# Eight x buffers instead of four, and the tap-line copies as twelve pieces on the sync engine's queue

## The chip, the cores and the metric

The kernel runs on the 8 cores of one Trainium2 chip. Each core runs the same program on its own data: four videos, two cores to a video, each core with four of its eight frames. No core waits for another. The time is device microseconds (us) of the slowest core. The engines of a core are TensorE (PE, with its weight loads PEld), VectorE (DVE), ScalarE (ACT), GpSimd (POOL) and SyncE (SP, which here only issues DMAs). The granted clock is the share of TensorE's full 2.4 GHz that the chip allows; it has the two levels 1.0 (2.4 GHz) and 0.5 (1.2 GHz).

## What is computed

The input is 32 frames of 56 x 56 positions and 96 channels. Two layers of a MetaFormer block are applied. Cut to what matters:

```python
# layer 0: token mixing by convolution
x = x + L0_conv(ln_c(x))        # project to q, context, gates; two depthwise convolutions over
                                # space (3x3, 5x5) and two over time (3, 5), each gated;
                                # out = (q * mod_space * mod_time) @ w_proj
x = x + L0_ffn(ln_t(x))         # 96 -> 384 -> 96, fp8 products, fp16 sums, relu
# layer 1
v = ln_c(x)
x = x + (conv5x5_depthwise(v) * alpha + bias) * v + v
x = x + L1_ffn(ln_t(x))
```

## The kernel before

A core holds its positions as 28 row pairs (R = 28, each of POS = 112 positions). The work has five stages, one after the other on every engine.

**Stage A**, 29 turns (`turns(R, 0, 1, turn)` and the like). For each row pair n: SP loads the x block of all eight frames (`load_x`, 112 x 768 fp32, 336 KB) into one of four slots of `a_x`; VectorE takes statistics (`bn_a`, line 289); ScalarE takes the square root (line 298); VectorE the reciprocal (303); POOL scales the block in place (311); PE transposes it (488) and makes the context (504), q (495) and the time context (513); ScalarE and VectorE carry the results out of PSUM. q goes to DRAM scratch by SP (`store_q`), from the two buffers of `a_q`. Load n waits for `a_tr`, the transposes of block n - 4, since it takes their slot. Order on VectorE in turn k: reciprocal k + 2, `s_out` k - 1, statistics k + 3, `t_out` k - 1. Order on SP in turn k: `load_x(k + 4)`, `store_q(k - 1)`, then small loads. ScalarE's copy of q (line 757) waits for the store of two blocks before.

**Stage B**, 48 pairs of channels. The spatial convolutions are products with band matrices, four channels to a band: `b_w0` (3x3, 4 x 228 columns) and `b_w1` (5x5, 4 x 340 columns), three buffers each (`BANDS = 3`). SP loads them (`load_w0`, `load_w1`, through `load_band`, line 359) when the products of the band three before are done (`b_s1`, `b_s2`); POOL zeroes what crosses the edge of a row (`cut_edges`, line 320), both bands of q at turn 2q - 4, and PE multiplies (550, 551, 567). VectorE and POOL do the gating.

**Stage C** finishes the convolution block and the first FFN in 28 pipelined turns; **stage G** is layer 1's convolution (bands `g_w`, five buffers, `load_gw`, also through `load_band`); **stage F** is the second FFN and the output.

The bands come from DRAM. A band row is a shifted window of one line of taps. The kernel first writes 16 copies of each line (`copies`, `COPIES = 16`) from the input `strips`, for the three kinds 0 (3x3), 1 (5x5) and 2 (layer 1): 96 channels times PITCH (228, 340, 340) numbers, plus an end piece of 448. `copy_strips(kind, r)` writes eight of the 16 lines of one kind, whole, in one DMA from ScalarE's queue: kinds 0 and 1 in turns 5, 8, 11 and 14 of stage A, kind 2 in turns 6 and 12 of stage B. SP waits for the copies of kinds 0 and 1 in turn `BANDS_FROM = 22` of stage A, ahead of the first three band loads, and for those of kind 2 ahead of stage C.

Of the kernel before, what the change touches and what calls it, by code (L numbers as in the profile page):

```python
# [31 lines left out]
POS = 2 * W  # L32
# [16 lines left out]
QUADS = C // 4  # L49
# [5 lines left out]
KINDS = ((3, 2 * POS), (5, 3 * POS), (5, 3 * POS))  # L55
STRIP = 3 * POS + 2 * W
PITCH = (2 * POS + 4, 3 * POS + 4, 3 * POS + 4)
LINE = tuple(C * p + STRIP for p in PITCH)
COPIES = 16
EDGE = 4  # L60
BANDS = 3
G_BANDS = 5
# [3 lines left out]
def metaformer(nc, x, strips, frame_taps, weights, ffn_weights_in, constants, out):  # L66
    q_dram = nc.dram_tensor("q_scratch", (R, C, HALF), F32).ap()
    copies = [nc.dram_tensor(f"strip_copies{i}", (COPIES, LINE[i]), F32).ap() for i in range(len(KINDS))]

# [18 lines left out]
    wh = w_all[:, WIDTHS[2]:WIDTHS[3]]  # L88
    consts = place("consts", [TP, TP + OWNP + TPOS + EDGE], F32)
    ident, tmean, lanes = consts[:, 0:TP], consts[:, TP:TP + OWNP], consts[:, TP + OWNP:TP + OWNP + TPOS]  # L90
# [40 lines left out]


    cursor[0] = bands_end
    XBUF = 4
    a_x = place("a_x", [POS, XBUF, T, C], F32)
    a_xT = place("a_xT", [C + 1, 2, HALF], F32)
    a_xB = place("a_xB", [C + 1, 2, TT * TP], F32)
# [36 lines left out]
    with ExitStack() as ctx:  # L174
        def sem(name):
            return ctx.enter_context(nc.semaphore(name))
# [19 lines left out]

        s_load_a, s_load_f, s_const_in = sem("w_loaded"), sem("ffn_w_loaded"), sem("consts_loaded")
        s_gate_in, s_tmix_in = sem("gate_scale_loaded"), sem("tmix_loaded")
        s_copied = [sem(f"strips_copied{i}") for i in range(len(KINDS))]
        s_id, s_cw, s_centred = sem("identities_made"), sem("w_centred_mm"), sem("w_centred")  # L200
        s_const, s_bias1 = sem("constants_set"), sem("gate_bias1_set")
        s_wT, s_quant, s_b8, s_bq = sem("w_transposed"), sem("w_quantised"), sem("b_fp8"), sem("b_quantised")
# [13 lines left out]

        a_x_in = [sem(f"a_x_in{u}") for u in range(XBUF)]
        a_tr = sem("a_transposed")
# [96 lines left out]
        x_row = lambda n: spat[:, OWN * n:OWN * n + OWN, 0:C]  # L315
        a_slot = lambda n: a_x[:, n % XBUF]

        def cut_edges(w, blocks):
            cols = w[:, :, W - 2:W - 2 + W * blocks].rearrange("p c (k n) -> p c k n", n=W)[:, :, :, 0:EDGE]
            return nc.gpsimd.tensor_tensor(cols, cols, edges[:].unsqueeze(1).unsqueeze(1).to_broadcast([POS, 4, blocks, EDGE]), ALU.mult)  # L320

# [19 lines left out]
        @block.sync  # L341
        def _(sp):
            def load_x(n):

                if 2 * (n - XBUF) + 2 > 0:
                    sp.wait_ge(a_tr, 2 * (n - XBUF) + 2)
                sp.dma_start(a_slot(n), x[n]).then_inc(a_x_in[n % XBUF], 16)

            def store_q(n):
                sp.wait_ge(a_q_out, n + 1)  # L350
                sp.dma_start(q_dram[n], a_q[:, n % 2, :]).then_inc(a_q_stored[n % 2], 16)

            def load_band(dst, kind, q, done):

                rows, run = POS // COPIES, 3 * PITCH[kind] + (2 * POS if kind == 0 else 3 * POS)
                line = copies[kind]
                src = bass.AP(tensor=line.tensor, offset=line.offset + POS + POS - 1 + 4 * q * PITCH[kind],
                              ap=[[LINE[kind] - rows, COPIES], [-1, rows], [1, run]])
                sp.dma_start(dst.rearrange("p c n -> p (c n)")[:, 0:run], src).then_inc(done, 16)

            def load_w0(q):
                if 2 * (q - BANDS) + 2 > 0:
                    sp.wait_ge(b_s1, 2 * (q - BANDS) + 2)
                load_band(b_w0[:, q % BANDS], 0, q, b_w0_in[q % BANDS])

            def load_w1(q):
                if 2 * (q - BANDS) + 2 > 0:
                    sp.wait_ge(b_s2, 2 * (q - BANDS) + 2)
                load_band(b_w1[:, q % BANDS], 1, q, b_w1_in[q % BANDS])

            def load_bands(q):
                load_w0(q)
                load_w1(q)

            def load_gw(i):
                if i - G_BANDS + 1 > 0:
                    sp.wait_ge(g_mm, i - G_BANDS + 1)
                load_band(g_w[:, i % G_BANDS], 2, i, g_w_in[i % G_BANDS])

            def load_q(n):  # L380

                if n - 1 > 0:
                    sp.wait_ge(c_qm_done, n - 1)
                sp.dma_start(c_q[:, n % 2, :], q_dram[n]).then_inc(c_q_in[n % 2], 16)

            def load_res(n):
                if n - 1 > 0:
                    sp.wait_ge(c_out, n - 1)
                sp.dma_start(c_x[:, n % 2], x[n][:, 0:OWN]).then_inc(c_x_in[n % 2], 16)

            def store_out(n):
                sp.wait_ge(sF[1].out, n + 1)
                sp.dma_start(out[n], x_row(n)).then_inc(f_stored, 16)


            load_x(0)
            sp.dma_start(consts[:], constants).then_inc(s_const_in, 16)
            sp.dma_start(w_all[:], weights).then_inc(s_load_a, 16)
            load_x(1)
            load_x(2)  # L400
            load_x(3)
            for l in range(2):
                sp.dma_start(p_ffn[:, l], ffn_weights_in[l][:, 0:FFN_COLS]).then_inc(s_load_f, 16)

            def load_tmix(t):

                reach = frame_taps.shape[1]
                src = bass.AP(tensor=frame_taps.tensor, offset=(T - 1 - t) * C, ap=[[0, TPOS], [reach * C, 2], [1, T * C]])
                sp.dma_start(tmix[TPOS * t:TPOS * t + TPOS].rearrange("p i t c -> p i (t c)"), src).then_inc(s_tmix_in, 16)

            def turn(k, a):
                a(load_x, k + 4)
                a(store_q, k - 1)
                if k == 2:
                    with nc.allow_non_contiguous_dma(reason="two numbers to a partition, once"):
                        sp.dma_start(gate_in[:], ffn_weights_in[0][:, FFN_COLS:]).then_inc(s_gate_in, 16)
                if 4 <= k < 4 + T:
                    load_tmix(k - 4)
                if k == BANDS_FROM:

                    sp.wait_ge(s_quant, 4)
                    sp.wait_ge(s_bq, 4)
                    sp.wait_ge(s_copied[0], 32)
                    sp.wait_ge(s_copied[1], 32)
                if BANDS_FROM <= k < BANDS_FROM + BANDS:
                    load_bands(k - BANDS_FROM)
            turns(R, 0, 1, turn)

            for q in range(BANDS, QUADS):
                load_bands(q)  # L430

            after_B(sp)
            for u in range(2):
                sp.wait_ge(a_q_stored[u], 16 * (R // 2))

            sp.wait_ge(s_copied[2], 32)

            def turn(k, c):
                c(load_q, k)
                c(load_res, k)  # L440

                if 2 < k <= 2 + G_BANDS:
                    load_gw(k - 3)
            turns(R, 0, 0, turn)

            for i in range(G_BANDS, QUADS):
                load_gw(i)
            for n in range(R):
                store_out(n)
            sp.wait_ge(f_stored, 16 * R)  # L450
# [263 lines left out]
        def _(act):  # L714
# [6 lines left out]
                nc.scalar.activation(w1q[l][:], ps[0:C, A_W[0], 0:HID], ACT.Copy, saturate=False).then_inc(s_quant, 1)  # L721
                nc.scalar.activation(w2q[l][:], ps[:, A_W[1], 0:HB * C].rearrange("p (m c) -> p m c", m=HB), ACT.Copy, saturate=False).then_inc(s_quant, 1)

            def copy_strips(kind, r):

                half = COPIES // 2
                back = POS * r if kind == 0 else 0
                dst = copies[kind][half * r:half * r + half, POS:LINE[kind]]
                src = strips[kind:kind + 1, 0:LINE[kind] - POS].to_broadcast([half, LINE[kind] - POS])
                dst = bass.AP(tensor=dst.tensor, offset=dst.offset - back, ap=dst.ap)  # L730
                act.dma_start(dst, src).then_inc(s_copied[kind], 16)

            def sd_a(n):
                norm_sd(act, nA, n, eps_c, T)

# [23 lines left out]
            def turn(k, a):  # L759
                a(sd_a, k + 2)  # L760
                a(xT_a, k)
                a(xB_a, k, 0)
                a(xB_a, k, 1)
                a(q_out, k - 1)
                if k in (4, 7):
                    ffn_weights((k - 1) // 3 - 1)
                if k in (5, 8, 11, 14):
                    copy_strips(*divmod((k - 5) // 3, 2))
            turns(R, 2, 1, turn)

            nc.scalar.activation(table_warm[:, 1:2], ones[:], ACT.Gelu)
# [49 lines left out]
                nc.scalar.activation(ps[:, B_TM[p % 2], 0:NT], ps[:, B_TM[p % 2], 0:NT], ACT.Gelu).then_inc(b_g3t, 1)  # L821

            def turn(k, b):
                if k in (6, 12):
                    copy_strips(2, k // 6 - 1)
                b(stage_s, k + 3)
                b(gelu_s1, k + 2)
                b(gelu_t2, k + 1)
                b(stage_t, k + 3)
                if k == -3:  # L830
                    pack_gates()
                b(gelu_t1, k + 2)
                b(gelu_s2, k + 1)
                b(gelu_t3, k)
# [528 lines left out]
```

## Time and profile before

| | |
|---|---|
| median of 3 runs | 672.54 us (670.28 to 674.18) |
| profiled execution | 672.64 us, of it the span of the slowest core (6) 670.8 us |
| spans of the 8 cores | 651.8 to 670.8 us |
| busy, core 6 | PE 91%, DVE 80%, ACT 66%, POOL 59% of the span |
| DMA | 76.35 MB, mean 114 GB/s |

The span runs from a core's first to its last instruction; the time of the execution is a little longer. The page and, unless a view names another core, the answers are of core 6, the slowest. In rows of a timeline the brackets give how long the engine sat idle before the instruction, and what ended that. In rows of stretches come the length, then busy time (and instructions) of PE, PEld, DVE, ACT and POOL, then granted clock, DMA share, GB/s.

### The profile page before, as it was taken

What the parts mean: (1) busy time and instruction counts of PE and PEld (TensorE: products, weight loads), DVE (VectorE), ACT (ScalarE), POOL (GpSimd) and SP (SyncE); (2) the same over time, 40 slices, a digit from 0 to 9 for tenths busy, and PEclk for the clock granted to TensorE, in tenths of its full rate; (3) what the DMA queues carried; (4) which work ended last, traced back from release to release, by engine and by line L of the source; (5) the groups of instructions that cost most, each with busy time, mean ns of one, the idle gap of its engine ahead of it and who ended that gap; (6) DMA issues with size and microseconds to landing.
All of it is one profiled execution on the core that took longest, in us unless ns stands there. A gap on an engine that the chain in (4) does not pass through costs nothing. (4 is left out here: it accounts for less than half of the span.)

```text
span 670.8 us, 14831 instructions; the slowest of 8 cores (651.8 to 670.8 us)
## 1 busy us (share of the span) xinstructions
PE 608.6 (91%) x5028; PEld 507.8 (76%) x5028; DVE 538.7 (80%) x1468; ACT 444.1 (66%) x850; POOL 392.5 (59%) x455
## 2 busy tenths in 40 slices
PE   4999899999999999999989999999968997777885
PEld 4888788889888888888867777777758997344453
DVE  3757436649999999999996999999973666999995
ACT  3655335568777777777735898888752222788895
POOL 5333223326888888888842588888887673022235
PEclk9999759999999999999999999999959999566555
DMA  6476524814656444444105722222104992012223
GB/s 170 133 198 192 200 63 124 241 56 118 185 146 191 122 124 123 123 122 122 38 18 152 204 70 73 75 63 77 39 1 114 240 265 75 1 41 53 52 53 93
DMA packets 36968, 76.35 MB, mean 114 GB/s; under 512 B 16314, under 2 KB 24954, under 8 KB 36766
## 3 DMA queue, kind: packets, MB, share of 16 engines
q1 hardware_dynamic: 36718, 69.76, 38.8%
q10 hardware_dynamic: 176, 5.64, 2.3%
q8 instruction: 42, 0.69, 0.4%
q14 instruction: 32, 0.26, 0.1%
HBM read 65.75 MB, written 15.28 MB: 121 GB/s over the span
## 5 line engine op out<-in xcount | busy, mean ns | idle before, releaser
L1253 POOL TENSOR_TENSOR spat<-spat,f_y 112x384 f32<-112x384 f32 x56 | 54.0, 964 | 79.2 <-DVE f_y L1101 79.2
L311 POOL TENSOR_TENSOR a_x<-a_x,st_rstd 112x768 f32<-112x768 f32 x28 | 41.2, 1471 | 87.2 <-DVE st_rstd L303 87.2
L637 PEld LDWEIGHTS ps<-w2q,f_h 128*128 128x128 fp8e5 x672 | 44.0, 119 | 52.8 <-issue 31.3
L861 ACT ACTIVATE f_h<-ps 128x1344 f16<-128x1344 f32 x56 | 72.2, 1289 | 7.6 <-DVE f_h L1086 6.3
L637 PE MATMUL ps<-w2q,f_h 128*128 128x96 fp8e5 x672 | 51.4, 244 | 21.2 <-ACT f_y L875 16.5
L1201 POOL TENSOR_TENSOR p1t<-g1t,tgate 64x392 f32<-64x392 f32 x48 | 48.7, 1016 | 32.3 <-DVE acct L1028 20.6
L513 PEld LDWEIGHTS ps<-w_all,a_xB 97*128 97x128 f32 x392 | 53.0, 208 | 18.2 <-issue 18.2
L567 PE MATMUL ps<-g1s,b_w 112*112 112x108 f32 (+1 forms) x576 | 65.7, 264 | 0.7 <-DVE spat L1017 0.7
L567 PEld LDWEIGHTS ps<-g1s,b_w 112*112 112x112 f32 x576 | 61.6, 177 | 5.7 <-issue 5.7
L567 PE MATMUL ps<-g_x,g_w 112*112 112x108 f32 (+1 forms) x576 | 57.7, 263 | 2.8 <-POOL g_x L1283 2.0
L567 PEld LDWEIGHTS ps<-g_x,g_w 112*112 112x112 f32 x576 | 57.2, 178 | 3.3 <-issue 3.1
L628 PE MATMUL ps<-f_xT,w1q 96*128 96x448 fp8e5 x168 | 56.4, 457 | 1.8 <-ACT f_h L861 1.3
L1077 DVE TENSOR_SCALAR f_h<-f_h,b1q 128x448 f16<-128x448 f16 x168 | 55.4, 384 | 2.9 <-ACT f_h L861 2.9
L513 PE MATMUL ps<-w_all,a_xB 97*128 97x99 f32 x392 | 52.5, 290 | 4.1 <-DVE second L955 4.1
L298 ACT ACTIVATE st_rstd<-stats,cols 112x4 f32<-112x4 f32 (+1 forms) x112 | 30.9, 294 | 37.5 <-DVE stats L289 37.5
L289 DVE BATCH_NORM_STATS2 stats<-spat 112x6 f32<-112x192 f32 x168 | 51.5, 348 | 1.8 <-POOL spat L1253 0.8
L1034 DVE TENSOR_TENSOR second<-acct,ps 64x196 f32<-64x196 f32 x96 | 49.5, 515 | 0.7
L1211 POOL TENSOR_TENSOR p2t<-g2t,tgate 64x392 f32<-64x392 f32 x48 | 48.7, 1015 | 0.0
L908 ACT ACTIVATE ps<-ps,cols,gate_in 112x448 f32<-112x448 f32 x24 | 16.7, 697 | 46.0 <-PE ps L567 46.0
L955 DVE COPY second<-ps 128x396 f32<-128x396 f32 (+1 forms) x56 | 28.3, 515 | 21.4 <-PE ps L513 19.8
L789 ACT ACTIVATE b_tx<-second 128x392 f32<-128x392 f32 x48 | 44.6, 929 | 0.0
L289 DVE BATCH_NORM_STATS2 stats<-a_x 112x6 f32<-112x192 f32 x112 | 32.1, 348 | 14.5 <-DMA a_x<-in_x 14.4
(118 smaller groups left out, 1676.0 us busy)
## 6 DMA issues: line engine op xcount, KB each, us to landing
b_w<-strip_copies SPq DMA_DIRECT2D x24, 593.2 KB, 5.0
g_w<-strip_copies SPq DMA_DIRECT2D x24, 593.2 KB, 7.0
b_w<-strip_copies SPq DMA_DIRECT2D x24, 397.2 KB, 5.0
a_x<-in_x SPq DMA_DIRECT2D x28, 336.0 KB, 3.6
q_scratch<-a_q SPq DMA_DIRECT2D x28, 168.0 KB, 3.4
c_q<-q_scratch SPq DMA_DIRECT2D x28, 168.0 KB, 2.3
c_x<-in_x SPq DMA_DIRECT2D x28, 168.0 KB, 2.3
y<-spat SPq DMA_DIRECT2D x28, 168.0 KB, 2.7
```

The costliest lines, as they stand in the source:

```text
L289: op = nc.vector.bn_stats(stats[:, s.slot + n % s.depth, i, :], src[:, 2 * i:2 * i + 2, :].rearrange("p t c -> p c t"))
L513: mm = nc.tensor.matmul(ps[:, A_T[h], CG * (b - lo):CG * (b - lo) + CG], a_xB[:, n % 2, TP * b:TP * b + TP], wft[:, :], start=True, stop=True)
L567: mm = nc.tensor.matmul(o[:, lo:hi], w[:, POS * (1 - off):POS * (2 - off)], rhs[:, lo + off * OWN:hi + off * OWN], start=(i == 0), stop=(i ...
L628: mm = nc.tensor.matmul(ps[:, f_bank(l, n) + m, 0:HALF], w1q[l][:, 128 * m:128 * m + 128], f_xT[:, n % DEPTH, :], start=True, stop=True)
L637: mm = nc.tensor.matmul(ps[:, F_Y, C * j:C * j + C], f_h8[:, n % 2, HALF * m + POS * j:HALF * m + POS * j + 128], w2q[l][:, m, :], start=( ...
L789: nc.scalar.activation(b_tx[:, p % 2], t_block_cols(p, TP), ACT.Copy).then_inc(b_tx_in, 1)
L861: nc.scalar.activation(f_h16[:, n % 2], ps[:, f_bank(l, n):f_bank(l, n) + HB, 0:HALF], ACT.Copy).then_inc(sF[l].h16, 1)
L1034: op = nc.vector.tensor_tensor(temp[0:OWNP, :, 2 * p + g], acct[0:OWNP, p % 2, g], ps[OWNP * g:OWNP * g + OWNP, B_TM[p % 2], 0:NT], ALU.add)
L1077: op = nc.vector.tensor_scalar(f_h16[:, n % 2, m, :], f_h16[:, n % 2, m, :], b1q[l][:, m:m + 1], 0.0, ALU.add, ALU.max)
L1201: nc.gpsimd.tensor_tensor(p1t[0:OWNP, p % 2], g1t[0:OWNP, p % 2], both(tgate[0:OWNP, 0]), ALU.mult).then_inc(b_p1t, 1)
L1211: nc.gpsimd.tensor_tensor(p2t[0:OWNP, p % 2], g2t[0:OWNP, p % 2], both(tgate[0:OWNP, 1]), ALU.mult).then_inc(b_p2t, 1)
L1253: nc.gpsimd.tensor_tensor(x_row(n), x_row(n), f_y[:, n % DEPTH], ALU.add).then_inc(sF[l].out, 1)
```

## The change

`a_x` has eight slots, so load n waits for the transposes of block n - 8; four more blocks are loaded before the first turn. `copy_strips` and its calls on ScalarE go. In their place `copy_piece(kind, j)` copies 24 channels of a kind to all 16 lines in one DMA on SP's queue, four pieces to a kind, each with a semaphore of its own. Pieces (0, 0) and (1, 0) are issued in turns 12 and 14 of stage A; the other ten between band loads of stage B: kinds 0 and 1 ahead of the bands 3, 5 and 7, kind 2 ahead of the bands 9, 12, 15 and 18. Every band load first waits for its piece; the waits for whole kinds go.

```diff
--- before.py
+++ after.py
@@ -57,6 +57,7 @@
 PITCH = (2 * POS + 4, 3 * POS + 4, 3 * POS + 4)
 LINE = tuple(C * p + STRIP for p in PITCH)
 COPIES = 16
+PIECE = 6
 EDGE = 4
 BANDS = 3
 G_BANDS = 5
@@ -131,7 +132,7 @@
 
 
     cursor[0] = bands_end
-    XBUF = 4
+    XBUF = 8
     a_x = place("a_x", [POS, XBUF, T, C], F32)
     a_xT = place("a_xT", [C + 1, 2, HALF], F32)
     a_xB = place("a_xB", [C + 1, 2, TT * TP], F32)
@@ -196,7 +197,7 @@
 
         s_load_a, s_load_f, s_const_in = sem("w_loaded"), sem("ffn_w_loaded"), sem("consts_loaded")
         s_gate_in, s_tmix_in = sem("gate_scale_loaded"), sem("tmix_loaded")
-        s_copied = [sem(f"strips_copied{i}") for i in range(len(KINDS))]
+        s_copied = [[sem(f"strips{i}_copied{j}") for j in range(QUADS // PIECE)] for i in range(len(KINDS))]
         s_id, s_cw, s_centred = sem("identities_made"), sem("w_centred_mm"), sem("w_centred")
         s_const, s_bias1 = sem("constants_set"), sem("gate_bias1_set")
         s_wT, s_quant, s_b8, s_bq = sem("w_transposed"), sem("w_quantised"), sem("b_fp8"), sem("b_quantised")
@@ -350,8 +351,18 @@
                 sp.wait_ge(a_q_out, n + 1)
                 sp.dma_start(q_dram[n], a_q[:, n % 2, :]).then_inc(a_q_stored[n % 2], 16)
 
+            def copy_piece(kind, j):
+
+                pitch, line = PITCH[kind], LINE[kind]
+                lo, hi = (4 * PIECE * j * pitch + 2 * POS if j else POS), 4 * PIECE * (j + 1) * pitch + 2 * POS
+                half, back = COPIES // 2, POS if kind == 0 else 0
+                dst = bass.AP(tensor=copies[kind].tensor, offset=copies[kind].offset + lo, ap=[[half * line, 2], [line, half], [1, hi - lo]])
+                src = bass.AP(tensor=strips.tensor, offset=strips.offset + kind * max(LINE) + lo - POS, ap=[[back, 2], [0, half], [1, hi - lo]])
+                sp.dma_start(dst, src).then_inc(s_copied[kind][j], 16)
+
             def load_band(dst, kind, q, done):
 
+                sp.wait_ge(s_copied[kind][q // PIECE], 16)
                 rows, run = POS // COPIES, 3 * PITCH[kind] + (2 * POS if kind == 0 else 3 * POS)
                 line = copies[kind]
                 src = bass.AP(tensor=line.tensor, offset=line.offset + POS + POS - 1 + 4 * q * PITCH[kind],
@@ -401,6 +412,8 @@
             load_x(3)
             for l in range(2):
                 sp.dma_start(p_ffn[:, l], ffn_weights_in[l][:, 0:FFN_COLS]).then_inc(s_load_f, 16)
+            for n in range(4, XBUF):
+                load_x(n)
 
             def load_tmix(t):
 
@@ -409,31 +422,34 @@
                 sp.dma_start(tmix[TPOS * t:TPOS * t + TPOS].rearrange("p i t c -> p i (t c)"), src).then_inc(s_tmix_in, 16)
 
             def turn(k, a):
-                a(load_x, k + 4)
+                a(load_x, k + XBUF)
                 a(store_q, k - 1)
                 if k == 2:
                     with nc.allow_non_contiguous_dma(reason="two numbers to a partition, once"):
                         sp.dma_start(gate_in[:], ffn_weights_in[0][:, FFN_COLS:]).then_inc(s_gate_in, 16)
                 if 4 <= k < 4 + T:
                     load_tmix(k - 4)
+                if k in (12, 14):
+                    copy_piece(k // 2 - 6, 0)
                 if k == BANDS_FROM:
 
                     sp.wait_ge(s_quant, 4)
                     sp.wait_ge(s_bq, 4)
-                    sp.wait_ge(s_copied[0], 32)
-                    sp.wait_ge(s_copied[1], 32)
                 if BANDS_FROM <= k < BANDS_FROM + BANDS:
                     load_bands(k - BANDS_FROM)
             turns(R, 0, 1, turn)
 
             for q in range(BANDS, QUADS):
+                if q % 2 == 1 and q // 2 <= 3:
+                    copy_piece(0, q // 2)
+                    copy_piece(1, q // 2)
+                if q in (9, 12, 15, 18):
+                    copy_piece(2, q // 3 - 3)
                 load_bands(q)
 
             after_B(sp)
             for u in range(2):
                 sp.wait_ge(a_q_stored[u], 16 * (R // 2))
-
-            sp.wait_ge(s_copied[2], 32)
 
             def turn(k, c):
                 c(load_q, k)
@@ -721,15 +737,6 @@
                 nc.scalar.activation(w1q[l][:], ps[0:C, A_W[0], 0:HID], ACT.Copy, saturate=False).then_inc(s_quant, 1)
                 nc.scalar.activation(w2q[l][:], ps[:, A_W[1], 0:HB * C].rearrange("p (m c) -> p m c", m=HB), ACT.Copy, saturate=False).then_inc(s_quant, 1)
 
-            def copy_strips(kind, r):
-
-                half = COPIES // 2
-                back = POS * r if kind == 0 else 0
-                dst = copies[kind][half * r:half * r + half, POS:LINE[kind]]
-                src = strips[kind:kind + 1, 0:LINE[kind] - POS].to_broadcast([half, LINE[kind] - POS])
-                dst = bass.AP(tensor=dst.tensor, offset=dst.offset - back, ap=dst.ap)
-                act.dma_start(dst, src).then_inc(s_copied[kind], 16)
-
             def sd_a(n):
                 norm_sd(act, nA, n, eps_c, T)
 
@@ -764,8 +771,6 @@
                 a(q_out, k - 1)
                 if k in (4, 7):
                     ffn_weights((k - 1) // 3 - 1)
-                if k in (5, 8, 11, 14):
-                    copy_strips(*divmod((k - 5) // 3, 2))
             turns(R, 2, 1, turn)
 
             nc.scalar.activation(table_warm[:, 1:2], ones[:], ACT.Gelu)
@@ -821,8 +826,6 @@
                 nc.scalar.activation(ps[:, B_TM[p % 2], 0:NT], ps[:, B_TM[p % 2], 0:NT], ACT.Gelu).then_inc(b_g3t, 1)
 
             def turn(k, b):
-                if k in (6, 12):
-                    copy_strips(2, k // 6 - 1)
                 b(stage_s, k + 3)
                 b(gelu_s1, k + 2)
                 b(gelu_t2, k + 1)
```

## Rows read from the trace of the kernel before

**Rows 1.** The table of cores (span, mean granted TensorE clock)
```profile
core 0: 651.9 us, clock 0.917
core 3: 663.7 us, clock 0.905
core 4: 669.9 us, clock 0.896
core 6: 670.8 us, clock 0.897
```

**Rows 2.** The page, granted TensorE clock in 40 equal slices, core 6
```profile
PEclk9999759999999999999999999999959999566555
```

**Rows 3.** Line 513, cores 0, 3, 4, 6: ns min/median/max, first to last start
```profile
L513 PE MATMUL ps<-w_all,a_xB x392: 247/275/323, 15.3 to 124.8; 97*128 97x99 f32 x196
L513 PE MATMUL ps<-w_all,a_xB x392: 247/275/506, 15.2 to 130.7; 97*128 97x99 f32 x196
L513 PE MATMUL ps<-w_all,a_xB x392: 247/275/423, 14.6 to 127.1; 97*128 97x99 f32 x196
L513 PE MATMUL ps<-w_all,a_xB x392: 247/275/422, 17.0 to 142.2; 97*128 97x99 f32 x196
```

**Rows 4.** Timeline of stage A, core 6 (start us, us, [idle]); last row core 2
```profile
59.23 0.31 SPq L347 DMA_DIRECT2D a_x<-in_x  x1
59.99 0.65 ACTq L731 DMA_DIRECT2D strip_copies<-in_strips  x1
60.56 0.31 SPq L351 DMA_DIRECT2D q_scratch<-a_q  x1
63.07 0.31 SPq L347 DMA_DIRECT2D a_x<-in_x  x1
70.12 0.54 ACT L757 ACTIVATE a_q<-ps 96x448 f32<-96x448 f32 x1 [2.67 <-DMA q_scratch<-a_q]
72.73 1.15 DVE L289 BATCH_NORM_STATS2 stats<-a_x 112x6 f32<-112x192 f32 x4 [5.63 <-DMA a_x<-in_x]
74.49 2.11 PE L513 MATMUL ps<-w_all,a_xB 97*128 97x99 f32 x14 [2.72 <-DVE second L955]
...
67.83 1.15 DVE L289 BATCH_NORM_STATS2 stats<-a_x 112x6 f32<-112x192 f32 x4 [4.11 <-DMA a_x<-in_x]
```

**Rows 5.** Stretches of stage A, core 6: stretch, length, busy (x), clock, DMA, GB/s
```profile
61.00:66.00 5.00, 5.00 (x46) 4.60 (x45) 3.29 (x10) 2.62 (x7) 1.47 (x1) 1.00 0.94 259
80.00:90.00 10.00, 10.00 (x43) 8.61 (x42) 3.27 (x10) 3.12 (x8) 1.47 (x1) 0.50 0.40 135
```

**Rows 6.** Stage B, core 6: one stretch, then timeline of SP and POOL
```profile
150.00:330.00 180.00, 179.54 (x1412) 157.08 (x1411) 176.23 (x431) 140.98 (x309) 150.33 (x176) 1.00 0.46 132
...
163.37 0.54 SPq L359 DMA_DIRECT2D b_w<-strip_copies  x1
...
171.74 0.54 SPq L359 DMA_DIRECT2D b_w<-strip_copies  x1
...
178.01 1.46 POOL L320 TENSOR_TENSOR b_w<-b_w,consts 112x48 f32<-112x48 f32 x2
```

**Rows 7.** The page: DMA queue (packets, MB, share), then issues (KB, us to landing)
```profile
q10 hardware_dynamic: 176, 5.64, 2.3%
...
b_w<-strip_copies SPq DMA_DIRECT2D x24, 593.2 KB, 5.0
g_w<-strip_copies SPq DMA_DIRECT2D x24, 593.2 KB, 7.0
...
a_x<-in_x SPq DMA_DIRECT2D x28, 336.0 KB, 3.6
q_scratch<-a_q SPq DMA_DIRECT2D x28, 168.0 KB, 3.4
```

**Rows 8.** The stretch 340 to 360 us on core 0, then on core 4
```profile
340.00:360.00 20.00, 19.67 (x179) 15.43 (x177) 15.95 (x38) 14.14 (x24) 9.11 (x10) 1.00 0.77 196
...
340.00:360.00 20.00, 20.00 (x90) 15.38 (x88) 6.25 (x14) 5.05 (x10) 3.31 (x4) 0.51 0.30 75
```

## The prediction

> **What bounds the kernel now.** The time is that of the slowest of eight cores, so I began with the table of cores [rows 1]. The cores do equal work, yet their spans differ by 18.9 us (651.9 and 670.8), and the longer span goes with the lower granted clock. The page's clock line for core 6 has two dips ahead of the end, in its slices 4 and 5 (67 to 101 us) and before stage G [rows 2]; so the question is less which engine is fullest than where core 6 loses what core 0 does not. The places where the stages end tell it: the last of the 392 products that end stage A (line 513) starts at 124.8 us on core 0, 130.7 on core 3, 127.1 on core 4 and 142.2 on core 6 [rows 3]. From there to the end of the span core 0 takes 651.9 - 124.8 = 527.1 us, core 3 533.0, core 4 542.8, core 6 528.6. So cores 0 and 6 differ in stage A alone; core 4 loses its time later.
>
> Next the timeline of stage A on core 6 [rows 4]. SP loads one x block each turn: 59.23 to 63.07 is a turn of 3.84 us, with PE full [rows 4, 5]. One turn later VectorE wants the statistics of the next x block. Its load was issued at 63.07; VectorE is ready at 72.73 - 5.63 = 67.10 and gets the block at 72.73. ScalarE meanwhile waits 2.67 us for a store of q. PE starts again at 74.49, after 2.72 us of nothing, and then crawls: 43 instructions in the 10 us from 80 to 90 us, where it had 46 in the 5 us from 61 to 66, with the granted clock at 0.50, the lower of the two levels (1.2 GHz), and PE still full [rows 5]. The page's clock line shows it recover in the slice that begins at 100.6 us [rows 2]. What is late is in front of it: a tap-line copy that ScalarE's queue issued at 59.99, and a DMA share of 0.94 over 61 to 66 us [rows 5]. Core 2 has a similar wait (4.11 us at 67.83, [rows 4]) and ends early: the same stall costs 2 us if the clock stays up and 15 or more if it falls.
>
> Stage B, 150 to 330 us, has PE busy for 179.5 of 180 us and VectorE for 176.2 [rows 6]; nothing in the change shortens it.
>
> **Eight x buffers.** With four, the load of block n is issued when block n-4 has been transposed, about one turn before the statistics of block n: 63.07 to 67.10, 4.0 us of allowance against a median landing of 3.6 us [rows 4, 7]. The allowance with eight is four turns more, 4.0 + 4 x 3.84 = 19.4 us. The longest landing that I see is this one, 9.7 us, so it is covered twice. The cost: four more loads are issued ahead of the turns, behind the weights that the start waits for, and ahead of stores of q that come much later. On SP they are four issues of 0.31 us [rows 4]. I take nothing for it; the bound is 4 x 0.31 = 1.3 us.
>
> **The copies leave ScalarE's queue.** Four issues of about 0.65 us (one row of them is shown) leave ScalarE in stage A and two in stage B [rows 4]. They lay beside full PE turns, so I take 0 (bound 6 x 0.65 = 3.9 us gained). The stores of q keep two buffers: the store of 60.56 was needed at 70.12 - 2.67 = 67.45, so one has 6.9 us, 3.5 more than its median of 3.4 [rows 4, 7]. In stage A only the pieces (0,0) and (1,0) are left, 16 rows of 22.3 and 33.1 KB, 357 and 529 KB, where the four copies before were each half of a whole kind (eight rows of 88.9 or 131.9 KB). The old copies moved 5.64 MB in 2.3% of 16 engines' 670.8 us [rows 7], that is 22.9 GB/s for one engine. If a piece spreads its 16 rows over 16 engines it takes 1.0 and 1.4 us, below the 3.5 us that a store of q has. Cost 0.
>
> **Ten pieces in stage B.** They stand in SP's order ahead of the band loads 3, 5, 7 (two each) and 9, 12, 15, 18 (one each). The issue itself does not wait, so the two of q = 3 go out at the end of stage A, and the others right behind the second load of the band before. Behind each piece SP holds the next band loads, and behind those POOL's edge cut and then PE. The tightest load is that of w1: for q = 5 it is issued at 171.74, and its cut is the second of the pair that starts at 178.01, so about 179.0; with a landing of 5.0 to 5.5 us some 1.8 us are to spare [rows 6, 7]. The pieces go out at 163.37 + 0.54, 7.8 us before it. At 16 engines two pieces (350 + 522 KB) take 2.4 us and are gone well before 171.74. The two issues put off the load of w0, which has several us. Cost 0. The new wait in front of every band load is for a piece issued at least three bands earlier (q = 6 needs that of q = 3), 24 us, against a copy of a few us: 0. The bound upward is the rival below.
>
> **The sum.** With no lateness stage A is turns of 3.84 us. On core 6 the products of line 513 begin at 17.0 us in turn 1 [rows 3] and end in turn 28; 27 turns add 103.7 and the last group of 14 products about 1.7: 122.4. I take 122.5 on every core. That gives 19.7 us on core 6, 4.6 on core 4, 2.3 on core 0. Then the cores keep their rest: 122.5 + 527.1 = 649.6 (core 0), 651.1 (core 6), 655.5 (core 3), 665.3 (core 4). The launch adds 672.64 - 670.8 = 1.84 us (the profiled execution is 0.1 us from the median of the runs shown, so I need no further correction).
>
> So the end passes from stage A to whatever made core 4 late. That is again the clock: over 340 to 360 us, just after the change from stage B to stage C, core 4 was granted 0.51 and core 0 1.00, and core 4 had 90 PE instructions where core 0 had 179 [rows 8]. It costs core 4 11 to 12 us (542.8 against 527 to 533 elsewhere). In the same view of all eight cores only core 4 had that long low stretch. The change does not touch the transition. If each core has it with a chance of 1 in 8, an execution has at least one with 1 - (7/8)^8 = 0.66; one case in eight is thin evidence, so I put it a little over even. With it: 122.5 + 528.6 + 11.3 + 1.84 = 664; to 667 if it meets a core like core 4. Without: 122.5 + 533.0 + 1.84 = 657.
>
> **The rivals.** (a) The pieces use few engines. This one ends slower. Their destination is written as 2 x 8 rows, not 16. If the two outer rows set the spread, a piece runs on two engines, 45.8 GB/s. In stage B the pieces of q = 5 then need 872 / 45.8 = 19 us behind the landing of the load before (163.37 + 5.5 = 168.9), and the band's own data 2 to 3 us more: about 191 against 179.0, 12 us late, again at q = 7; the four pieces of kind 2 (11.4 us) end near 180.3 and make their band 4 us late each. 2 x 12 + 4 x 4 = 40 us, less what POOL (busy 150.3 of 180 us, [rows 6]) takes back, and with PE idle gaps of the size that let the clock fall in stage A. Time: 664 + 25 to 40, 689 to 704, I say 695. It decides from the point where the pieces keep an engine for more than 7.8 + 1.8 = 9.6 us, that is on fewer than about four engines. For it: the spelling of the destination. Against it: a band load, whose DRAM side is written in three dimensions too (16 x 7 rows), lands 593 KB in 5.0 us, 119 GB/s or more than five engines' worth [rows 7], and two dimensions of 2 and 8 rows that follow each other at one stride are the same as 16. The Trainium skill, DMA: Bandwidth & Descriptors, section "Why a DMA increments its semaphore by 16 and not by 1", says that a transfer is spread over the largest number up to 16 that divides the slowest dimension of both sides as the instruction carries it. By that page the answer hangs on whether the two outer dimensions are merged before the instruction is made: by 16 the sum is 664, by 2 it is 695. No row of before shows a copy with that destination.
>
> (b) The gain of stage A does not reach the end: core 4's rest stays (665.3 + 1.84 = 667) and, now that all cores run in step, stage G, where bands of 593 KB are loaded one after the other, costs 2 to 4 us more. Then 669 to 671, no difference. For it: the landing there is 7.0 us against 5.0 in stage B for as many bytes [rows 7]. Against it: the spans differ by 18.9 us at most [rows 1], so the late stages of the cores already ran nearly together.
>
> (c) The x loads were not the cause and the clock falls anyway in stage A. Time 671 to 674. Against it: the fall follows the gap that ends with the late block.
>
> **Chances.** Forecast, stalls of stage A gone: 0.72 (with the long low stretch after stage B 0.40, 662 to 668; without it 0.32, 653 to 659). (a) 0.13. (b) 0.09. (c) 0.06. Predicted: 664. Half a per cent of 672.5 is 3.4 us and about what a measurement tells from nothing: faster is below 669.2. From (b), half counts as faster. Faster 0.77, same 0.09, slower 0.14. The range 652 to 675 leaves out (a) and a little below; the forecast's own range is 653 to 668.
>
> **What would show it.** Right: stage A's last product at 121 to 124 us on all cores, the wait of VectorE for x under 1 us, clock 1.00 through stage A, POOL's waits for bands in stage B near nothing, slowest core set after 330 us by a low clock. Wrong: pieces whose packets keep few engines for 8 us or more and POOL waiting for b_w in stage B; or a store of q that ScalarE waits for behind the pieces (0,0) and (1,0); or the clock falling in stage A with no wait for x before it.

## The result: slower, 688.4 us

The changed kernel takes 688.39 us (median of 4 runs), the kernel before 672.17 us in the same session; the ratio is 1.022 with a 95% interval of 1.017 to 1.027. The profiled execution took 687.25 us, its slowest core 685.3. The forecast was 664, with a range of 652 to 675 and a chance of 0.77 for faster. Rival (a), which was given 0.13, is what happened. Some executions, of the kernel before too, run with the four cores of one die at a lower clock; ratios leave them out, and the profiled time stands where a median would mix them in, though the profile of e2_xbuf8 below is itself of such an execution.

All eight cores are now late, their spans 677.0 to 685.3 us. The table of cores of the changed kernel, to be laid beside [rows 1]:

```profile
core 0: 684.1 us, clock 0.893
core 1: 685.3 us, clock 0.901
core 4: 677.0 us, clock 0.908
core 5: 678.6 us, clock 0.900
```

Line 529 of the changed kernel is line 513 of before. Its last start, the end of stage A, on cores 0, 1 and 5, against [rows 3]; then the last tm product (line 603) of core 1, which closes stage B:

```profile
L529 PE MATMUL ps<-w_all,a_xB x392: 247/275/422, 15.3 to 135.5; 97*128 97x99 f32 x196
L529 PE MATMUL ps<-w_all,a_xB x392: 247/275/422, 17.3 to 134.1; 97*128 97x99 f32 x196
L529 PE MATMUL ps<-w_all,a_xB x392: 247/275/426, 15.6 to 127.4; 97*128 97x99 f32 x196
...
L603 PE MATMUL ps<-g2t,consts x192: 329/340/380, 147.2 to 354.2; 128*64 128x196 f32 x192
```

The forecast had 122.5 us here on every core. Stage A was to shrink to that and ended at 127.4 to 136.5; stage B lasted 220.1 to 222.4 us on the eight cores, where every core of before took 202 to 203. The later stages changed little. Stage C, from the last tm product to POOL's first cut of a `g_w` band, takes 160.9 to 163.8 us (160.9 to 172.3 before). Stage G, from there to its last product (line 583), takes 58.3 to 62.2 us (58.9 to 63.2 before), but 65.3 on core 1, the slowest.

What holds stage A, in the timeline of core 1, to be laid beside [rows 4]:

```profile
69.46 0.64 SPq L361 DMA_DIRECT2D strip_copies<-in_strips  x1
74.05 0.31 SPq L352 DMA_DIRECT2D q_scratch<-a_q  x1
79.40 1.15 DVE L290 BATCH_NORM_STATS2 stats<-a_x 112x6 f32<-112x192 f32 x4
85.98 0.54 ACT L764 ACTIVATE a_q<-ps 96x448 f32<-96x448 f32 x1 [6.14 <-DMA q_scratch<-a_q]
86.66 1.78 PE L511 MATMUL ps<-a_xT,w_all 97*96 97x448 f32 x2 [3.56 <-ACT a_q L764]
```

And the stretch that follows, to be laid beside [rows 5]:

```profile
90.00:100.00 10.00, 10.00 (x47) 9.13 (x47) 3.92 (x11) 2.68 (x6) 2.00 (x2) 0.50 0.22 65
```

The statistics of x wait for nothing now (the row at 79.40). The piece (1,0) goes out at 69.46, the store of q behind it at 74.05, and ScalarE needs that store at 85.98 - 6.14 = 79.84 and gets it 11.9 us after its issue. The packets of this piece, 33.1 KB each, are under way from 74.25 to 84.15 us. PE stands for 3.56 us and then works at the lower clock of 0.50, as it did in [rows 5]. All eight cores waited like this for a store of q, 5.4 to 6.2 us at the longest, and all eight fell to the lower clock between 83 and 86 us. So the gap that the change took away at the x loads it made again, a few turns later, at the stores of q.

What holds stage B, again on core 1. First the stretch of [rows 6]:

```profile
150.00:330.00 180.00, 164.62 (x1273) 144.52 (x1272) 159.38 (x397) 127.16 (x278) 127.83 (x158) 0.97 0.46 136
```

The time that POOL's edge cut of the bands (line 321) sat idle for their loads (us, times), from the view of that line:

```profile
  DMA b_w<-strip_copies: 22.0, 12
```

One of these waits in the timeline:

```profile
198.76 0.27 POOL L321 TENSOR_TENSOR b_w<-b_w,consts 112x48 f32<-112x48 f32 x1 [3.06 <-DMA b_w<-strip_copies]
```

The DMA issues between 183 and 195 us (KB, us to landing):

```profile
b_w<-strip_copies SPq DMA_DIRECT2D x1, 593.2 KB, 10.6
b_w<-strip_copies SPq DMA_DIRECT2D x1, 397.2 KB, 10.5
```

And a stretch in which hardly anything but a piece moved:

```profile
184.90:188.50 3.60, 3.60 (x30) 3.21 (x30) 3.01 (x8) 2.32 (x7) 3.02 (x5) 1.00 0.14 60
```

POOL waits 22.0 us, in twelve waits, for bands whose load landed in 5.0 us before ([rows 7]) and takes 10.6 in the stretch shown. PE and VectorE, which filled the stretch from 150 to 330 us before, have 15 and 17 us less in it. The last row points at the cause: a DMA share of 0.14, of 16 engines that is 2.2. A piece runs on two, as its packets show in the next section. The rule that the prediction cited is in the Trainium skill, DMA: Bandwidth & Descriptors, section "Why a DMA increments its semaphore by 16 and not by 1": a transfer runs on the largest number of engines, up to 16, that divides the slowest dimension of both sides as the instruction carries it. The trace agrees with it for the dimensions as written, 2 x 8, unmerged, and in the runs below for 8 and 4 outermost.

A part of stage B's loss is again the clock. It fell two or three times on each core in this stage, first between 170 and 178 us, for 10.2 to 17.1 us together, where no core of before had a low clock between 140 and 325 us. The first fall on core 1:

```profile
177.40:184.00 6.60, 3.86 (x15) 3.86 (x16) 0.65 (x2) 1.01 (x3) 3.58 (x6) 0.50 0.21 64
```

How the 18 to 20 us divide between waits and lower clock was not taken apart.

### The profile page after: what moved, and what is told of

Its sections match the earlier page's. It is cut to its first block and busy times, and to the rows that moved or that the text cites. A ratio compares the mean times of both kernels' runs of the same rounds, so it can differ in the third digit from the quotient of the medians.

```text
span 685.3 us, 14896 instructions; the slowest of 8 cores (677.0 to 685.3 us)
## 1 busy us (share of the span) xinstructions
PE 604.8 (88%) x5028; PEld 506.3 (74%) x5028; DVE 540.7 (79%) x1468; ACT 444.6 (65%) x850; POOL 383.5 (56%) x455
## 5 line engine op out<-in xcount | busy, mean ns | idle before, releaser
L583 PE MATMUL ps<-g_x,g_w 112*112 112x108 f32 (+1 forms) x576 | 60.9, 267 | 5.0 <-issue 2.6
L583 PEld LDWEIGHTS ps<-g_x,g_w 112*112 112x112 f32 x576 | 59.1, 182 | 6.7 <-issue 6.4
L529 PEld LDWEIGHTS ps<-w_all,a_xB 97*128 97x128 f32 x392 | 51.1, 202 | 12.4 <-issue 12.4
L1080 DVE TENSOR_SCALAR f_h<-f_h,b1q 128x448 f16<-128x448 f16 x168 | 57.2, 394 | 1.4 <-ACT f_h L864 1.4
L566 PE MATMUL ps<-b_su,b_w 112*112 112x112 f32 x192 | 39.6, 289 | 16.4 <-POOL b_su L1194 16.2
L529 PE MATMUL ps<-w_all,a_xB 97*128 97x99 f32 x392 | 50.5, 283 | 0.0
L566 PEld LDWEIGHTS ps<-b_su,b_w 112*112 112x112 f32 x192 | 27.1, 181 | 30.9 <-POOL b_su L1194 23.5
```

The costliest lines, as they stand in the source:

```text
L529: mm = nc.tensor.matmul(ps[:, A_T[h], CG * (b - lo):CG * (b - lo) + CG], a_xB[:, n % 2, TP * b:TP * b + TP], wft[:, :], start=True, stop=True)
L566: nc.tensor.matmul(o, w[:, 0:POS], up[:, OWN:OWN + NS], start=True, stop=False)
L583: mm = nc.tensor.matmul(o[:, lo:hi], w[:, POS * (1 - off):POS * (2 - off)], rhs[:, lo + off * OWN:hi + off * OWN], start=(i == 0), stop=(i ...
L1080: op = nc.vector.tensor_scalar(f_h16[:, n % 2, m, :], f_h16[:, n % 2, m, :], b1q[l][:, m:m + 1], 0.0, ALU.add, ALU.max)
```

## The experiments

Stage lengths are from each run's profile, first and last of the eight cores. "A" is the last start of the products that end it, "B" from there to the last tm product. The kernels without an interval were run once, beside a run of before that took 672.2 us.

| kernel | engines of a piece, x / q buffers | A ends | B takes | profiled time | ratio to before |
|---|---|---|---|---|---|
| before | (ScalarE's queue), 4 / 2 | 124.8 to 142.2 | 202.1 to 203.1 | 672.6 | |
| changed | 2, 8 / 2 | 127.4 to 136.5 | 220.1 to 222.4 | 687.3 | 1.022 (1.017 to 1.027) |
| e1_eight | 8, 8 / 2 | 120.2 to 122.5 | 202.3 to 203.2 | 665.4 | 0.987 (0.978 to 0.996) |
| e2_xbuf8 | (ScalarE's queue), 8 / 2 | 121.6 to 140.8 | 202.3 to 207.0 | 671.6 | 1.005 (0.998 to 1.012) |
| e3_pieces2_x4 | 2, 4 / 2 | 129.2 to 138.7 | 218.3 to 224.7 | 694.4 | 1.035 (1.030 to 1.040) |
| e4_pieces8_x4 | 8, 4 / 2 | 120.5 to 133.4 | 202.2 to 203.8 | 667.1 | 0.992 (0.985 to 0.999) |
| e6_four | 4, 8 / 2 | 120.4 to 123.0 | 202.2 to 204.2 | 657.8 | one run |
| e7_twoA_eightB | 2 in A, 8 in B, 8 / 2 | 127.9 to 139.0 | 202.2 to 203.0 | 672.2 | one run |
| e8_x8q4 | (ScalarE's queue), 8 / 4 | 119.9 to 121.9 | 202.9 to 208.6 | 660.9 | one run |
| e9_q4two | 2, 8 / 4 | 120.0 to 121.7 | 220.0 to 224.6 | 684.7 | one run |
| e5_warm | 8, 8 / 2, warming | 120.4 to 122.2 | 203.2 to 204.1 | 653.8 | 0.973 (0.966 to 0.981) |
| e10_all | 8, 8 / 4, warming | 120.1 to 133.9 | 203.5 to 204.7 | 664.4 | 0.977 (0.967 to 0.987) |

**The number of engines alone: e1_eight.** The same bytes, queue and places, with the two outer dimensions in the other order:

```diff
-dst = bass.AP(..., ap=[[half * line, 2], [line, half], [1, hi - lo]])
-src = bass.AP(..., ap=[[back, 2], [0, half], [1, hi - lo]])
+dst = bass.AP(..., ap=[[line, half], [half * line, 2], [1, hi - lo]])
+src = bass.AP(..., ap=[[0, half], [back, 2], [1, hi - lo]])
```

> The changed kernel with one edit: the two outer dimensions of a piece's access patterns change places on both sides, so that 8 rows stand outermost and 2 inside; the same bytes, the same queue, the same places. Theory E (a piece is slow because it keeps two DMA engines): a piece of 357 KB takes 2 to 3 us in place of 8, stage B goes back from 222 us to 202 to 204, stage A ends at 122 to 125 us with the clock at 1.0 throughout, POOL waits under 1 us for b_w, total 655 to 667 us. Rival Q (what hurts is that the copies stand in SP's queue ahead of the band loads and the stores of q, whatever their spread): stage B stays above 212 us, total 678 to 690.

Theory E's case; stage A even ends a little earlier than it says. The end of stage A on cores 0 and 2 of e1_eight, in the view of line 529:

```profile
L529 PE MATMUL ps<-w_all,a_xB x392: 247/275/275, 15.5 to 120.9; 97*128 97x99 f32 x196
L529 PE MATMUL ps<-w_all,a_xB x392: 247/275/275, 17.1 to 122.5; 97*128 97x99 f32 x196
```

POOL's wait for bands in stage B on core 2, the slowest:

```profile
  DMA b_w<-strip_copies: 0.4, 1
```

Its stretch of stage B:

```profile
150.00:330.00 180.00, 177.41 (x1379) 153.78 (x1379) 177.66 (x437) 135.03 (x296) 146.83 (x169) 0.99 0.46 128
```

And the DMA issues of its page:

```profile
b_w<-strip_copies SPq DMA_DIRECT2D x24, 397.2 KB, 5.3
a_x<-in_x SPq DMA_DIRECT2D x28, 336.0 KB, 3.4
q_scratch<-a_q SPq DMA_DIRECT2D x28, 168.0 KB, 2.6
```

The longest product of line 529 is 275 ns, where it was 422 and 506 in [rows 3]: the clock never fell in stage A. From 20 us on no core waits for an x block or for a store of q in stage A. POOL's 22.0 us are 0.4, and the slowest store of q after the start lands in 4.9 us, where it was 11.9 in the changed kernel. Rival Q is out: the same pieces at the same places in SP's queue, on eight engines, cost neither stage anything that shows. The total of 665 us is at the upper end of the theory's span; core 2 makes it, as the table of cores shows:

```profile
core 1: 653.9 us, clock 0.916
core 2: 663.5 us, clock 0.907
core 7: 652.0 us, clock 0.921
```

Its stretch from 330 to 350 us, after stage B, and that of core 0:

```profile
330.00:350.00 20.00, 19.21 (x94) 15.79 (x93) 7.86 (x16) 3.73 (x10) 2.94 (x6) 0.50 0.24 61
...
330.00:350.00 20.00, 18.55 (x162) 14.82 (x161) 13.45 (x30) 10.19 (x19) 5.37 (x9) 1.00 0.56 153
```

That is what the prediction had named from core 4 of before [rows 8], on another core.

**Where it decides: e6_four.**

```diff
+for r in range(2 if kind == 0 else 1):
+    rows = half if kind == 0 else COPIES
+    dst = bass.AP(..., ap=[[rows // 4 * line, 4], [line, rows // 4], [1, hi - lo]])
+    src = bass.AP(..., ap=[[0, 4], [0, rows // 4], [1, hi - lo]])
```

> The changed kernel with each piece on four DMA engines (4 rows outermost and 4 inside for kinds 1 and 2; kind 0 as two copies of 8 rows, 4 outermost and 2 inside). It tests the point at which the prediction's rival decides: pieces that keep an engine over 9.6 us. Theory E: a row of 21.9 KB takes 0.81 us and one of 32.6 KB 1.21 us on an engine, so the two pieces of a band keep four engines 3.2 + 4.8 = 8.1 us: stage B 202.5 to 206 us, stage A 121 to 125, total 655 to 670. If any uneven spread costs in proportion (half of what two engines cost): stage B 211 to 213, total 670 to 677.

Stage B 202.2 to 204.2 us, stage A 123.0 at most, POOL's wait for bands 2.0 us in four waits on the slowest core: half the engines of e1_eight cost about 1 us, and the cost is not in proportion. That fits a loss which starts where the pieces outlast the time until the next load of w1 and its 1.8 us to spare; the point itself, between four engines and two, was not measured.

The number of engines can be read from the packets. In stretches where nothing but a piece moves, two of its packets are under way at once in the changed kernel (163.6 to 167.0 us, core 0), four in e6_four (208.3 to 211.5 us, core 1) and eight in e1_eight (128.0 to 130.1 us, core 2). A packet of 32.6 KB takes 1.21 us with two engines at work and with four, 27 GB/s for one engine. The stretch of e6_four:

```profile
208.30:211.50 3.20, 3.14 (x27) 2.47 (x26) 3.20 (x9) 2.79 (x6) 3.20 (x5) 1.00 0.21 92
```

**One part alone: e2_xbuf8 and e3_pieces2_x4.** The first is the kernel before with `XBUF = 8` and its loads, the second the changed kernel with `XBUF = 4`.

> The kernel before with eight x buffers alone; the copies stay on ScalarE's queue, half a kind at a time. If the late x block alone made the gaps of stage A: VectorE's wait for x goes from 14.4 us to under 2, stage A ends at 122 to 124 on every core, total 655 to 667. If the stores of q, which keep two buffers, are as late as the x blocks: ScalarE still waits 2 to 6 us for them around the copies, stage A ends at 124 to 132, total 660 to 670.

> The changed kernel with four x buffers again: the move of the copies alone, on two engines. Theory E: the x load behind each of the pieces (0,0) and (1,0) is 4 to 9 us late where it has 4 us, so stage A ends at 130 to 145 us; stage B 220 to 223 us as in the changed kernel; total 690 to 702. If eight x buffers did nothing in the changed kernel: total 685 to 690, as there.

In e2_xbuf8 the second case came, and worse than I had put it. Core 0, from its waits (us in total, times, longest):

```profile
ACT a_q L759 <- DMA q_scratch<-a_q: 10.5, 3, 5.5
DVE stats L289 <- DMA a_x<-in_x: 1.9, 2, 1.2
```

Its end of stage A (line 515 there):

```profile
L515 PE MATMUL ps<-w_all,a_xB x392: 247/275/422, 16.9 to 140.8; 97*128 97x99 f32 x196
```

VectorE's wait for x is gone, ScalarE's for stores of q has taken its place, and the kernel's time does not change (0.998 to 1.012). In e3_pieces2_x4 VectorE waits 12.2 us for x on the slowest core and stage B is as slow as in the changed kernel: of the two parts the move costs, on two engines, and the buffers give back about 7 us of it (694.4 against 687.3).

**The same with short pieces: e4_pieces8_x4.** Both edits together: `XBUF = 4`, and the swap of e1_eight.

> Four x buffers, and the pieces with the dimensions swapped (8 rows outermost). Theory E: a piece delays the load behind it by 2 to 3 us, less than its allowance of 4 us minus the landing of 3.6 allows to hide wholly, so stage A ends at 122 to 127; stage B 202 to 204; total 656 to 668. With it and the run of eight buffers the share of the x buffers can be read: expected under 4 us once the copies are short. Rival Q: stage B above 212.

Stage B as expected. Stage A misses: it ends at up to 133.4 us (core 2, the slowest), where VectorE waits 10.1 us for x in seven waits, so four buffers are too few even for loads that no copy holds up for long. The last of these waits, 4.3 us, ends at 108.65 us, behind the six first band loads, which SP issued from 98.23 us on; on four of the eight cores, core 2 among them, the clock fell at 111 to 112 us. The x buffers are worth up to 11 us of stage A on a core once the pieces are short (133.4 against 122.5 us), where under 4 had been expected.

**Which of stage A and stage B: e7_twoA_eightB, and the other pool: e8_x8q4 and e9_q4two.** The first takes the two-engine form only if `j == 0 and kind < 2`. The others have `QBUF = 4` buffers of q: `a_q[:, n % QBUF, :]`, four semaphores, and `16 * (n // QBUF)` in the wait; e8_x8q4 on top of e2_xbuf8, e9_q4two on top of the changed kernel.

> The changed kernel with only the two pieces of stage A on two engines, the ten of stage B on eight. Theory E with additive costs: stage A as in the changed kernel (127 to 137 us, clock down near 84 us), stage B 202 to 204, total 664 to 676. If the late pieces of stage A also cause what stage B lost (they are the first ones it needs): stage B above 210.

> The kernel before with eight x buffers and four q buffers instead of two, the copies still on ScalarE's queue. Theory: in stage A a transfer that is late by up to 10 us hurts through either pool of buffers; with eight x buffers alone ScalarE's wait for stores of q took over (10.5 us) and stage A still ended at up to 140.8. With both pools deep the waits of stage A for any DMA are under 1.5 us after the start, stage A ends at 120 to 124 us on every core without the copies having moved at all; total 655 to 667. Rival (the clock falls around 70 us by itself when the copies run): stage A ends above 128 on some core with no wait for a DMA before it.

> The changed kernel (pieces on two engines) with four q buffers instead of two. Theory: what stage A lost there is ScalarE's wait for the stores of q behind the piece (1,0); with four buffers a store has 7.7 us more, so stage A ends at 120 to 124 us with the clock at 1.0, while stage B stays at 220 to 223; total 668 to 680. Rival (x loads or the start lose it): stage A stays at 127 to 137.

All three went as expected, but for one total. e7_twoA_eightB: the clock down on all eight cores between 82 and 85 us, ScalarE waiting 6.6 us for stores of q on the slowest core, stage B whole; 672.2, what the kernel before took. e9_q4two: stage A at 120.0 to 121.7 with no wait for a store on the slowest core, stage B 220.0 to 224.6; its total of 684.7 is above what I had expected, since core 4 had the long low clock after stage B (stage C 172.3 us). So the two stages lose apart from each other: stage A by the two-engine pieces with only two q buffers, stage B by the ten two-engine pieces in it. e8_x8q4: stage A is clean with the copies still on ScalarE's queue. The transfers there are as late as ever (an x load lands in up to 13.3 us on core 7); with both pools deep only one core waits for any of them after the start, 1.9 us. Its stage B is up to 5.5 us longer than that of before on some cores, where the cut of a band waits up to 2.9 us about 14 us after the first copy of kind 2 was issued. I did not follow that further.

**The passage after stage B: e5_warm and e10_all.**

```diff
                 b(s2, k + 1)
+                if k == PAIRS - 2:
+                    keep_warm(B_S1, WARM_C)
                 b(tm, k)
+                if k == PAIRS - 2:
+                    keep_warm(B_S1, WARM_C)
...
                 c(tr_s, k)
+                if k == 0:
+                    keep_warm(X, WARM_C)
```

> The changed kernel with the dimensions swapped (eight engines) and three bursts of four warming products on PE where stage B goes over into stage C: after the last s2 product, after the last tm but one, and behind the first transposes of stage C. Theory W (the thin PE work of that passage lets the clock fall, in some cores for 24 to 27 us): no core shows a low clock between 320 and 360 us, stage C takes 161 to 162 us on all of them, the slowest core is 650 to 657 us, the time 652 to 659. If the bursts only lengthen the passage: stage B or C grows by 1 to 3 us on every core and the low stretches come as before.

> The same with four q buffers as well. Both pools of stage A are then deep and the pieces short. Stage A ends at 120 to 122 us on every core, as with eight engines alone, since no wait for a store of q was left there: no more than 1 us from the run without them, time 652 to 659.

Theory W: stage C takes 159.9 to 160.5 us on all cores where it took 160.9 to 172.3 in e1_eight, stage B 1 us more, and the slowest core is at 651.8 us. In the ten profiles without the bursts, 80 cores, 41 had some low clock just after stage B (between 325 and 367 us), four of them for 24 to 27 us; in the two with the bursts none of 16. The table of cores of e5_warm, three rows:

```profile
core 2: 647.6 us, clock 0.928
core 5: 649.8 us, clock 0.920
core 6: 651.8 us, clock 0.918
```

And the stretch after stage B on core 6:

```profile
330.00:350.00 20.00, 19.34 (x168) 15.38 (x167) 13.55 (x30) 10.97 (x19) 6.18 (x10) 1.00 0.65 159
```

At 0.973 of the kernel before (0.966 to 0.981) it is faster than the kernel before and the changed one. Its runs of 653.8 to 654.7 us stand against 657.0 to 665.7 us of e1_eight, which were taken in another session. Four more q buffers on top give nothing that shows (e10_all, 0.967 to 0.987). Its profiled 664.4 us is core 7 alone, where the clock was at 0.50 from 13 to 40 us; the other cores of that run lie between 647.5 and 651.5. That dip at the start is one more matter of chance, which none of my runs takes away; its stretch on core 7:

```profile
15.00:40.00 25.00, 25.00 (x110) 22.03 (x110) 9.56 (x28) 7.17 (x17) 5.03 (x4) 0.50 0.41 105
```

## Why the prediction was wrong

**The step that failed** is the condition in "If a piece spreads its 16 rows over 16 engines it takes 1.0 and 1.4 us", and with it both "Cost 0" of the pieces. The two pieces of stage A ran on two engines and took 8.1 and 9.9 us on core 1. Stage A ended at 127.4 to 136.5 us in place of 122.5, and stage B took 18 to 20 us more in place of nothing. The rows of before could not settle it, and I put 0.13 on the other answer. Two arguments carried that, both weak: a band load on 16 engines has 16 rows outermost, so it says nothing of a 2 outermost; and that two dimensions at one stride are the same as 16 rows holds for the addresses, not for how the copy is spread. Kinds 1 and 2 have that one stride on both sides and still ran on two engines. The rule, put to the dimensions as they are written, gave two engines, and only a merge of the two dimensions on the way would have given 16; (a) deserved far more than 0.13.

**Rival (a), its size.** It named the place, w1's edge cut on POOL, and the time 689 to 704, its single number 695; 688.4 came. That its total is nearly met is in part luck, since two terms were off in opposite ways. Stage B lost 18 to 20 us and not 25 to 40: I divided by 45.8 GB/s for two engines, where their packets show 2 x 27, and POOL's longest wait for a band was 7.3 us in place of 12. And (a) was added to a stage A of 122.5 us, where the stage lost 5 to 14 us: for the piece (1,0) the prediction has the 3.5 us that a store of q can be late, but it never set the two-engine time of 529 / 45.8 = 11.6 us against it.

**Where a little loss decides.** "Fewer than about four engines": four engines lost about 1 us, two lost 18 to 20. Right, as far as these two cases go.

**Eight x buffers.** That VectorE would no longer wait for x: right (from 14.4 us to nothing after the start). That this was the cause of the gap: half right. The same late transfers also sat in the stores of q, 2.67 us in [rows 4], and these set the stage as soon as x was deep (e2_xbuf8). Nor is it the wait alone that makes a core late: all eight cores of before waited 12.1 to 18.2 us for x between 20 and 140 us, and the two that ended stage A last, cores 1 and 6, are those whose clock fell for over 20 us. The sum of stage A, 122.5 us, was right for the kernel in which both are in time: 120.2 to 122.5 in e1_eight.

**What is late next.** That the slowest core is then made by a long low clock after stage B: right in e1_eight, whose profiled time of 665.4 us lies 1.4 from the sum. The chance of it, 1 in 8 for a core, was read from one case; the runs have 4 in 80.

**Rivals (b) and (c).** Stage G got no longer with the cores in step (58.5 to 63.2 us in e1_eight, 58.9 to 63.2 before), so (b) is out. (c) is out: with both pools deep (e8_x8q4), or with eight x buffers and short copies (e1_eight), the clock stays up in stage A on every core.

## What to carry to other kernels

When a copy is written with more than one row dimension, look at what stands outermost on both sides: write the larger dimension there (here 8 in place of 2), and check in the profile that the DMA share of a lone copy is not 2 engines of 16. When transfers are late for a while, every pool of buffers that they pass is a place where it can show; deepen or price all of them, since the engine that stops waiting at one waits at the next. And where the slowest of eight cores is the time, find the passages in which PE stalls or its work is thin. The stalls of stage A cost a core 2 to 3 us while the clock stayed up and 15 to 20 when it fell for long, and the passage after stage B cost 11 more when it fell for 24 to 27 us. There a few warming products kept the clock up.

## What the runs showed of the hardware that I had not expected

A copy from DRAM to DRAM whose outermost dimension is 2 runs on 2 of 16 DMA engines (share 0.14 in a stretch with no other transfer), and what SP issues behind it is late although the other engines are nearly idle: a band of 593 KB landed in 10.6 us in place of 5.0. With 4 and 8 outermost the delay all but vanished (POOL's waits for bands in stage B 2.0 and 0.4 us in place of 22.0).

The fall of the clock in one and the same passage differs between the cores of one run. In e1_eight the last three idle gaps of PE in and behind stage B agree within 0.02 us on cores 0, 1, 2, 4, 6 and 7 (0.68, 0.93 and 0.30 us on core 0). The clock then fell for 3.4 us on core 0, 27.3 on core 2 and 6.8 on core 4, and not at all on cores 1, 6 and 7. In the ten profiles without bursts this passage left the clock up on 39 of 80 cores, lowered it for 3.4 or 6.8 us on 37 and for 24 to 27 us on 4.
